# A graph mixer on eight cores: diagonal tiles loaded once, gates kept in SBUF, and new orders of work

## The edit

1. The diagonal tiles are no longer loaded a second time as part of adj's upper pieces. The one copy in the K buffer is turned by TensorE into PSUM (`turn_diagonal`, w) and added on VectorE (`add_diagonal`, w). The diagonal tiles of adj come with the lower pieces instead, for the second mixer.
2. The sigmoid writes the gates into SBUF, at the mirrored tiles' places in the adjacency buffer (`gate_place`); `times_gate` reads them there. The PSUM banks for gates go from three to two (the third holds the turned diagonal tile), and a bank is free again after the sigmoid, not after the multiplication.
3. x is loaded before the first row.
4. The three adds on GpSimd go to VectorE.
5. All orders are new, turning U included; a first sigmoid on ScalarE stands ahead of its order. The first layer norm after the first mixer has its steps in another order.

```diff
 def lower_pieces(N):
-    return [(m, p * N // 2, min(m * P, (p + 1) * N // 2)) for p in range(2) for m in range(1 + p * T // 2, T)]
+    return [(m, p * N // 2, min((m + 1) * P, (p + 1) * N // 2)) for p in range(2) for m in range(p * T // 2, T)]
+def beside_diagonal(m, lo):
+    return max(lo, (m + 1) * P)
...
-    GATES = 3
+    GATES = 2
+    DIAGONAL = 2
...
-    AIDED = [0, 1, 2]
...
-    TENSOR_ORDER = ("ggggtgggggtttttggtt01ggg10ggtgtt10gtgtgt01gtgtgt01gtggt10gtgtgt01gtgttgt10tgtggt"
-                    "tgt100gtggt10gttt000001l11111")
-    VECTOR_ORDER = ("mmaxmymaamsmaamvmbasabmammaaammmsbaammsabmaammasbmaammasbmaammasbmaammasbmaammas"
-                    "mbasmabmaammsbasbmaasmbmsabmsbsb")
-    SCALAR_ORDER = ("sssusssesqseseeesdesedesssesdsseessdeesedsseessdseesesdseeessedseeseseedssedsees"
-                    "edssedesdededd")
-    GPSIMD_ORDER = ("aaarrrrrrrrrrrrrrrr")
+    TENSOR_ORDER = ("RLRLgwgggtggggwgggtggttgggwg1gtttg0gtgwtg0gg1tgtwgt1gttg1tgwg0t0gtgw1tggtt0gtwgtg100gwtt"
+                    "t1wgt10ttwttw0101wttgtw1wtt0wt000001l1111")
+    VECTOR_ORDER = ("xRyaRwammaammawsmamvbaammsawammbamamwsaambmamawmsbamamaamwsbmaammsbawmaaammwsbmaammaswba"
+                    "mawmmsabmaswbmaawmmasbmawmawsmsbaawbsmbwsmbsb")
+    SCALAR_ORDER = ("LLUqssssesssssssUssessdesessesesdsseseedsesseedsesseesdesseedssesesdeseeedeseedeedseedsee"
+                    "eedededdd")
...
+        def gate_place(m, c):
+            return Wt[:, first_tile(m, c):TC * (c + 1), m * P:(m + 1) * P]
...
         def _(sp):
...
-                sp.dma_start(Wt[:, m, lo:hi], rows_of(upper, src, w)).then_inc(w_in[m][q], 16)
+                beside = beside_diagonal(m, lo)
+                if beside < hi:
+                    sp.dma_start(Wt[:, m, beside:hi], rows_of(upper, src, hi - beside)).then_inc(w_in[m][q], 16)
...
             sp.dma_start(u_in, U.rearrange("p (t r) -> p t r", t=T)).then_inc(u_loaded, 16)
+            sp.dma_start(xr[:, :], x).then_inc(x_in, 16)
             for m in range(T):
                 for q in range(len(w_in[m])):
                     load_row(m, q)
-                if m == 0:
-                    sp.dma_start(xr[:, :], x).then_inc(x_in, 16)
...
             def gate(u):
                 m, c = UNITS[u]
                 if u >= GATES:
-                    pe.wait_ge(k_made, u - GATES + 1)
+                    pe.wait_ge(gated, u - GATES + 1)
...
+            def turn_diagonal(m):
+                wait_unit_in(pe, m, m // TC)
+                if m:
+                    pe.wait_ge(diag_added, m)
+                nc.tensor.transpose(gates[:, DIAGONAL, 0:P], Kt[:, row_at(m):row_at(m) + P], ident[:, :])\
+                  .then_inc(diag_turned, 1)
...
-                nc.scalar.activation(gates[:, u % GATES, 0:n], gates[:, u % GATES, 0:n], ACT.Sigmoid).then_inc(gated, 1)
+                nc.scalar.activation(gate_place(m, c), by_tile(gates[:, u % GATES, 0:unit_cols(m, c)]), ACT.Sigmoid).then_inc(gated, 1)
...
+            def add_diagonal(m):
+                mine = Kt[:, row_at(m):row_at(m) + P]
+                dve.wait_ge(diag_turned, m + 1)
+                nc.vector.tensor_tensor(mine, mine, gates[:, DIAGONAL, 0:P], ALU.add).then_inc(diag_added, 1)
...
             def times_gate(u):
...
-                nc.vector.scalar_tensor_tensor(out=Kt[:, at:at + n], in0=Kt[:, at:at + n], scalar=1.0,
-                                               in1=gates[:, u % GATES, 0:n], op0=ALU.mult, op1=ALU.mult,
+                mine = by_tile(Kt[:, at:at + n])
+                nc.vector.scalar_tensor_tensor(out=mine, in0=mine, scalar=1.0, in1=gate_place(m, c), op0=ALU.mult, op1=ALU.mult,
                                                accum_out=rows[:, m, c:c + 1]).then_inc(k_made, 1)
...
             for p in range(2):
                 q = 2 * p
-                first_residual(q)
-                first_residual(q + 1)
+                first_centre(q, first_residual(q, 0, Q))
+                first_residual(q + 1, 0, Q // 2)
                 first_variance(q)
+                second_summed = first_residual(q + 1, Q // 2, Q)
                 first_relu(q)
+                first_centre(q + 1, second_summed)
                 first_variance(q + 1)
                 first_relu(q + 1)
```

More of the change, by code:

```diff
@@ L105, in turn_unit, with add_cols, adds_up_to @@
         return max(UNITS.index((m + k - 1, n // TC)) for n, m, k in TURNS[f])
-    AIDED = [0, 1, 2]
-    def aided_before(u):
-        return sum(v < u for v in AIDED)
-    TENSOR_ORDER = ("ggggtgggggtttttggtt01ggg10ggtgtt10gtgtgt01gtgtgt01gtggt10gtgtgt01gtgttgt10tgtggt"
-                    "tgt100gtggt10gttt000001l11111")
-    VECTOR_ORDER = ("mmaxmymaamsmaamvmbasabmammaaammmsbaammsabmaammasbmaammasbmaammasbmaammasbmaammas"
-                    "mbasmabmaammsbasbmaasmbmsabmsbsb")
-    SCALAR_ORDER = ("sssusssesqseseeesdesedesssesdsseessdeesedsseessdseesesdseeessedseeseseedssedsees"
-                    "edssedesdededd")
-    GPSIMD_ORDER = ("aaarrrrrrrrrrrrrrrr")
+    def add_cols(m, c):
+        return unit_cols(m, c) - (P if c == m // TC else 0)
+    def adds_up_to(u):
+        return sum(add_cols(*UNITS[v]) > 0 for v in range(u + 1))
+    TENSOR_ORDER = ("RLRLgwgggtggggwgggtggttgggwg1gtttg0gtgwtg0gg1tgtwgt1gttg1tgwg0t0gtgw1tggtt0gtwgtg100gwtt"
+                    "t1wgt10ttwttw0101wttgtw1wtt0wt000001l1111")
+    VECTOR_ORDER = ("xRyaRwammaammawsmamvbaammsawammbamamwsaambmamawmsbamamaamwsbmaammsbawmaaammwsbmaammaswba"
+                    "mawmmsabmaswbmaawmmasbmawmawsmsbaawbsmbwsmbsb")
+    SCALAR_ORDER = ("LLUqssssesssssssUssessdesessesesdsseseedsesseedsesseesdesseedssesesdeseeedeseedeedsedsee"
+                    "eedededdd")
     def in_order(order):
@@ L188, in adjacency_mixer, with by_tile @@
         cat = [early(T - 1 - side, T * P // 2).bitcast(bf16).rearrange("p (t k) -> p t k", t=T) for side in range(2)]
+        def gate_place(m, c):
+            return Wt[:, first_tile(m, c):TC * (c + 1), m * P:(m + 1) * P]
+        def by_tile(ap):
+            return ap.rearrange("p (t k) -> p t k", k=P)
         def freed(k):
@@ L214, in adjacency_mixer @@
         acc = ctx.enter_context(nc.psum_tensor("acc", [P, 2, CH], fp32))
-        gates = ctx.enter_context(nc.psum_tensor("gates", [P, GATES, CH], fp32))
+        gates = ctx.enter_context(nc.psum_tensor("gates", [P, GATES + 1, CH], fp32))
         turned = ctx.enter_context(nc.psum_tensor("turned", [P, TURNED, CH], fp32))
@@ L266, in adjacency_mixer @@
         summed = sem("summed")
-        aid_summed = sem("aid_summed")
+        diag_turned = sem("diagonal_turned")
+        diag_added = sem("diagonal_added")
         k_made = sem("k_made")
@@ L291, in adjacency_mixer, with wait_unit_in @@
         step = sem("vector_step")
-        def unit_in(m, c):
-            return w_in[m][[lo <= first_tile(m, c) * P < hi for row, lo, hi in UPPER if row == m].index(True)]
+        def wait_unit_in(engine, m, c):
+            q = [lo <= first_tile(m, c) * P < hi for row, lo, hi in UPPER if row == m].index(True)
+            lo, hi = [piece[1:] for piece in UPPER if piece[0] == m][q]
+            engine.wait_ge(w_in[m][q], 32 if beside_diagonal(m, lo) < hi else 16)
         block = ctx.enter_context(nc.Block())
@@ L317, in load_row @@
                 lo, hi = UPPER[i][1:]
-                w, src = hi - lo, sum(2 * P * (b - a) for _, a, b in UPPER[:i])
-                sp.dma_start(Wt[:, m, lo:hi], rows_of(upper, src, w)).then_inc(w_in[m][q], 16)
+                src = sum(P * (2 * b - beside_diagonal(row, a) - a) for row, a, b in UPPER[:i])
+                beside = beside_diagonal(m, lo)
+                if beside < hi:
+                    sp.dma_start(Wt[:, m, beside:hi], rows_of(upper, src, hi - beside)).then_inc(w_in[m][q], 16)
                 at = row_at(m) - m * P
-                sp.dma_start(Kt[:, at + lo:at + hi], rows_of(upper, src + P * w, w)).then_inc(w_in[m][q], 16)
+                sp.dma_start(Kt[:, at + lo:at + hi], rows_of(upper, src + P * (hi - beside), hi - lo)).then_inc(w_in[m][q], 16)
             sp.dma_start(u_in, U.rearrange("p (t r) -> p t r", t=T)).then_inc(u_loaded, 16)
+            sp.dma_start(xr[:, :], x).then_inc(x_in, 16)
             for m in range(T):
@@ L337, in load_lower @@
             def load_lower(m, p):
-                lo, hi = p * N // 2, min(m * P, (p + 1) * N // 2)
+                lo, hi = p * N // 2, min((m + 1) * P, (p + 1) * N // 2)
                 if m < T - 1:
@@ L347, in _ @@
             for p in range(2):
-                for m in range(1 + p * HT, T):
+                for m in range(p * HT, T):
                     load_lower(m, p)
@@ L360, in gate @@
                 if u >= GATES:
-                    pe.wait_ge(k_made, u - GATES + 1)
+                    pe.wait_ge(gated, u - GATES + 1)
+                if u == 0:
+                    pe.wait_ge(u_ready[1], 1)
+                    pe.wait_ge(u_ready[0], 1)
                 if u == UNITS.index((0, NC // 2)):
```

(103 more changed lines are left out.)

## The computation

```python
def _L0_gnn_ref(x, W, U, w_scale):            # W is adj, U is 2048 x 16
    Ws = 0.5 * (W + jnp.swapaxes(W, -1, -2))
    A = jax.nn.sigmoid(U @ U.T)
    K = Ws * A[None, :, :]
    deg = jnp.maximum(K.sum(axis=-1), EPS)
    d = jax.lax.rsqrt(deg)
    K = K * d[:, :, None] * d[:, None, :]
    return w_scale * jnp.einsum('bnm,bmc->bnc', K, x)

def _L1_gnn_ref(X, adj, W, b, gamma, beta):
    h = X
    for l in range(3):
        hw = jnp.einsum('bnd,de->bne', h, W[l])
        agg = jnp.einsum('bji,bjd->bid', adj, hw) + b[l]
        y = agg + h
        mu = jnp.mean(y, axis=-1, keepdims=True)
        var = jnp.mean(jnp.square(y - mu), axis=-1, keepdims=True)
        h = jax.nn.relu((y - mu) * jax.lax.rsqrt(var + EPS) * gamma[l] + beta[l])
    return h

h = jnp.maximum(_layernorm(x, axis=-1), 0.0)
x = x + _L0_gnn_ref(h, adj, L0_gnn_U, L0_gnn_w_scale)
h = jnp.maximum(_layernorm(x, axis=-1), 0.0)
x = x + _L1_gnn_ref(h, adj, L1_gnn_W, L1_gnn_b, L1_gnn_gamma, L1_gnn_beta)
```

## The kernel as it stood

| | before |
|---|---|
| time, median of 3 (lowest, highest) | 175.98 us (175.94, 176.88) |
| profiled execution: its own time | 176.15 us |
| profiled execution: span of the slowest core | 174.4 us |
| spans of the eight cores | 172.2 to 174.4 us |
| PE / DVE / ACT / POOL busy | 151.1 / 102.1 / 66.6 / 17.7 us |
| DMA: moved, mean rate | 27.47 MB, 158 GB/s |

### One profiled run, no edit

One profiled execution on the slowest core, in us unless ns is written; L12 is line 12 of the kernel. 1 busy time (PEld: TensorE's weight loads), 2 busy tenths in 40 slices (PEclk: granted clock), 3 DMA queues, 4 the chain that ended last, 5 costly groups with the idle time before them and its releaser, 6 DMA issues.

```text
span 174.4 us, 3200 instructions; the slowest of 8 cores (172.2 to 174.4 us)
## 1 busy us (share of the span) xinstructions
PE 151.1 (87%) x896; PEld 71.4 (41%) x896; DVE 102.1 (59%) x352; ACT 66.6 (38%) x226; POOL 17.7 (10%) x28
## 2 busy tenths in 40 slices
PE   0293699998999879999999999999999999999940
PEld 0261483554455433353333433433343445347620
DVE  3639989889788877175610174473047267604754
ACT  0647598795889859621300121010012110012120
POOL 2071020111116223600000000000000000000000
PEclk9999579999999999999999999999999999999995
DMA  5899999999999969999970000000000000000021
GB/s 83 276 315 311 319 339 339 331 326 291 304 313 318 302 164 245 324 323 342 319 276 2 0 2 0 4 0 0 0 4 0 0 0 2 4 0 0 4 90 30
DMA packets 13217, 27.47 MB, mean 158 GB/s; under 512 B 1936, under 2 KB 6032, under 8 KB 13200
## 3 DMA queue, kind: packets, MB, share of 16 engines
q1 hardware_dynamic: 13200, 27.27, 50.2%
HBM read 26.74 MB, written 0.52 MB: 156 GB/s over the span
## 4 chain that ended last, share of the span: by engine, by line
PE 57%; SPq 27%; DMA 7%; DVE 4%; issue 3%; ACT 1%; DVEq 0%; ACTq 0%
PE acc L436 44%; SPq L321 15%; SPq L319 11%; DMA k_upper<-upper 7%; PE gates L436 4%; PE acc L393 3%; PE turned L418 3%; PE turned L377 1%; DVE x_residual L722 1%; PE acc L396 1%; PE turned L415 1%; DVE k_upper L816 1%; SPq L328 0%; DVE k_upper L725 0%; DVE gates L704 0%
## 5 line engine op out<-in xcount | busy, mean ns | idle before, releaser
L436 PE MATMUL acc<-adjacency,k_upper 128*64 128x512 f32 (+1 forms) x384 | 76.9, 557 | 0.1
L436 PEld LDWEIGHTS acc<-adjacency,k_upper 128*64 128x64 f32 x384 | 27.3, 137 | 45.3 <-issue 43.3
L656 DVE TENSOR_TENSOR k_upper<-k_upper,adjacency 128x512 f32<-128x512 f32 (+3 forms) x37 | 21.5, 603 | 5.1 <-DMA k_upper<-upper 5.1
L511 ACT ACTIVATE adjacency<-turned 128x256 f32<-128x256 f32 (+1 forms) x64 | 22.9, 375 | 3.6 <-PE turned L377 3.4
L666 DVE SCALAR_TENSOR_TENSOR k_upper<-k_upper,gates 128x512 f32<-128x512 f32 (+3 forms) x40 | 23.3, 602 | 1.4 <-ACT gates L501 1.0
L758 DVE SCALAR_TENSOR_TENSOR k_upper<-turned,k_upper 128x64 f32<-128x64 f32 x32 | 4.9, 220 | 29.3 <-PE turned L418 29.3
L501 ACT ACTIVATE gates<-gates 128x512 f32<-128x512 f32 (+3 forms) x40 | 20.2, 525 | 4.8 <-PE gates L366 4.5
L396 PE MATMUL acc<-k_upper,degree_h 128*64 128x512 f32 (+3 forms) x80 | 21.4, 539 | 0.6 <-ACT degree_h L538 0.6
L519 ACT ACTIVATE product_out<-acc 128x512 f32<-128x512 f32 (+1 forms) x8 | 4.5, 566 | 43.6 <-PE acc L436 43.6
L377 PE MATMUL turned<-ident,k_upper 128*128 128x128 f32 x120 | 19.5, 296 | 1.3 <-DVE k_upper L666 1.3
L366 PE MATMUL gates<-u_right,u_left 128*128 128x512 bf16 (+3 forms) x40 | 14.3, 384 | 6.6 <-DVE k_upper L666 5.9
(11 more groups left out here) (76 smaller groups left out, 113.0 us busy)
## 6 DMA issues: line engine op xcount, KB each, us to landing
adjacency<-upper SPq DMA_DIRECT2D x9, 512.0 KB, 12.8
k_upper<-upper SPq DMA_DIRECT2D x9, 512.0 KB, 14.9
adjacency<-lower SPq DMA_DIRECT2D x8, 512.0 KB, 12.1
adjacency<-upper SPq DMA_DIRECT2D x7, 256.0 KB, 11.1
k_upper<-upper SPq DMA_DIRECT2D x7, 256.0 KB, 12.8
adjacency<-lower SPq DMA_DIRECT2D x2, 448.0 KB, 10.9
adjacency<-lower SPq DMA_DIRECT2D x2, 384.0 KB, 10.1
adjacency<-lower SPq DMA_DIRECT2D x2, 320.0 KB, 9.6
```

The source lines that it names most:

```text
L436: m = nc.tensor.matmul(acc_of(n)[a * C:(a + 1) * C, :], h[l][:, j * C:(j + 1) * C], Wt[:, j, c * CH + k0 * P:c * CH + k1 * P], start=(j == ...
L511: copy = nc.scalar.activation(Wt[:, n, first * P:(first + k) * P], turned[:, f % TURNED, at:at + k * P], ACT.Copy, accum_out=rows[:, n, NC ...
L656: nc.vector.tensor_tensor(Kt[:, at:at + n], Kt[:, at:at + n], Wt[:, m, lo:lo + n], ALU.add).then_inc(summed, 1)
```

## On the chip

Run time went down by 0.58%.

Over 20 executions of each, the changed kernel takes 175.24 us at the median and the kernel before 176.29 us: ratio 0.9942, 95% interval 0.9924 to 0.9960, so 1.05 us faster where 2.7 us were forecast. The same file run again on two more occasions gave 175.65 us beside 177.39 us (0.9893, 0.9851 to 0.9935) and 174.66 us beside 176.15 us (0.9908, 0.9879 to 0.9938). The kernel is faster, by 0.6 to 1.1%; between the medians lie 1.05, 1.74 and 1.49 us on the three occasions. One of the first 20 executions took 548.97 us, and the ratio leaves it out (without it the median of the changed kernel is 175.14 us); as it was also the profiled one, the profile after is that of the third occasion (an execution of 174.72 us).

The account below looks back on a forecast made before the run. It took the load stage before the first layer as the bound, with DMA full and VectorE, ScalarE and TensorE close behind. 175.98 - 2.0 (load stage) - 0.7 (behind the last load) = 173.3 us, range 170.9 to 175.7.

Parts of the forecast that it names:

- the 2.0 us booked for the load stage: Load stage before the first layer: VectorE follows the shortened upper loads by most of 3.3 us, taken as 2 us.
- the landing of the last upper piece: End of the load stage: lands at 61.9 us with the chain of waits through it; first layer's matmuls start at 78.87 us.
- by most of the 3.3 us, but not all: Load stage: 16 diagonal tiles, 1.05 MB, leave the upper loads, 3.3 us at 316 GB/s; VectorE can follow only partly.
- TensorE's 16 new transposes: Load stage: TensorE gets 16 more transposes where it is nearly full, busy 13.94 of 15 us; no time booked.
- The 0.7 us behind the stage: Between last load and first layer: residual partly off the way and one contraction fewer, together taken as 0.7 us saved.
- the second half residual: Behind the last load: a 0.91 us step, partly taken off the way to the first layer.
- one contraction fewer behind the first product: Behind the last load: one contraction fewer stands behind the leave; four records are 0.87 us.
- VectorE's account: VectorE: adds from GpSimd and 4.6 us diagonal adds, less 2.7 us saved, net 4.0 us more; against it 4.8 us load waits.
- 2.5 us forecast: Start of the kernel: work on x and first adds no longer wait for gates, so VectorE gains some 2.5 us.
- The direction: Whole kernel: faster by over 0.5% given 0.80, within 0.5% 0.11, slower by over 0.5% 0.09.

## Looking back

### Why the prediction was wrong

**The main cause.** The change took waiting off TensorE, and TensorE was busy for longer, which cost most of it again. As the mean of the eight cores, TensorE stood idle for 16.0 us before the first layer in the kernel before, and for 12.2 and 11.5 us in two traces of the changed kernel, 3.8 to 4.5 us less; but it was busy 61.8 us before that moment, and 64.9 and 64.7 us after the change, 3.0 to 3.2 us more. So the first layer started only 0.65 to 1.5 us earlier. From 26 us on TensorE, with VectorE and ScalarE close behind it in the fixed orders, is full in the changed kernel, and a load that ends earlier there finds no engine free for it; only at the start do the loads still bind. Two kernels beside it on one chip show this: the changed kernel took 174.66 us; with 4.3 MB of upper loads left out of the last twelve rows it took 174.76 us, and with 3.5 MB left out of the first four rows 173.13 us. The diagonal tiles taken from the upper loads are 1.05 MB, 3.3 us of transfer, but only four of the 16 lie in those first rows: at the rate of 1.5 us for 3.5 MB that is 0.1 us (an estimate).

**The step that failed** is the 2.0 us booked for the load stage, where 0.65 to 1.5 us came. It took the landing of the last upper piece as what sets the first layer's start, let VectorE follow that landing "by most of the 3.3 us, but not all", and gave TensorE's 16 new transposes no price, though it called TensorE nearly full. The reading of the kernel before was right as far as it went: a late load stood in the chain of waits of all eight cores, landing at 44.4 to 61.9 us. What it was worth was the error. From 26 to 62 us TensorE was idle for only 2.4 us in the kernel before, so earlier loads could give little more than that; with all 8.9 MB of transposed loads left out, 28 us of transfer, it went from 176.00 to 173.30 us, 2.7 us. With the change this idle time fell to 0.6 to 0.8 us, as hoped, and TensorE's 3.0 to 3.2 us of longer busy time stood against it. Then the late loads were no longer what bound most cores: in the two traces of the changed kernel the chain had no upper load that landed after 18 us on seven and on four cores.

**The 0.7 us behind the stage** were worth nothing, or less. They stood for the second half residual taken partly off the way to the first layer, and for one contraction fewer behind the first product. But in the kernel before, TensorE was at contractions until the first layer began (idle for at most 0.15 us just before it, on every core), so the residual was not what it waited for, and a contraction done earlier is still done by TensorE. In the changed kernel TensorE waits 0.43 us for the first relu, and the layers behind are 0.2 us longer, since ScalarE's copy of the next product comes later. The new order of the norm's steps does shorten the wait, from 1.12 to 0.43 us beside the changed kernel with the old order, but that wait came with the change; the times, 175.65 and 175.97 us, don't tell the two orders apart.

**VectorE's account** was right in its parts. 4.0 us more work were forecast, 3.3 us came (102.1 to 105.4 us). The diagonal adds took 283 ns each (0.29 us forecast), and at the start VectorE was busy 7.78 of 8 us, not 4.84, so 2.9 us earlier work against 2.5 us forecast.

**Both engines seem to cost, neither alone its busy time.** Without the diagonal adds the changed kernel took 173.97 us and without 15 of the diagonal turns 174.96 us, where the kernel before took 176.00 us. The first layer started at 74.8 and 75.4 us, against 76.2 to 77.1 us with both. So 4.6 us of adds were worth 1.4 to 2.3 us of start, and 15 of 16 turns (4.8 to 4.9 us busy for all 16) 0.8 to 1.7 us. The changed kernel itself was timed on other occasions, and one file differs by about 1 us of start between occasions, so these figures are rough; by the times, the adds cost 0.1 to 1.0 us and the turns nothing that can be told. Why the two don't add up was not tried. One reading is that the engines hand work to each other tile by tile, and what one saves the next one partly takes back. With the turns left out TensorE's busy time ahead of the first layer was 63.7 us, 1.0 us below the changed kernel's; for the other 2 us above the kernel before no run shows the source. The Trainium skill, page "Perfetto Trace Analysis", section "Identifying the Most-Contended Engine", says that matmul busy time is a bad measure of how near TensorE is to its peak, and that the busy share of the weight loads is a better one. This trace is in line with it: from 26 to 45 us matmuls are 18.65 of 19 us busy and weight loads 9.97, and the turns left out gave back far less than their busy time. That TensorE leaves no room for earlier loads is therefore taken from the late loads left out without effect, and not from its busy time alone.

**The direction** was right, in part for reasons that had no price. At the start x is loaded first and the first adds no longer wait for gates; and with the gates in SBUF a PSUM bank is free after the sigmoid. On the slowest cores TensorE's waits for a free gate bank fell from 5.9 us to 2.4 us. Up to 26 us TensorE's idle time, as the mean of the eight cores, fell from 13.0 us to 10.7 and 10.2 us. With the transposed loads left out of both, the two kernels are equal (173.07 and 173.30 us), so this better start roughly pays for the diagonal's work on the engines. That is an inference; the start's parts were not undone one by one.

### What to carry to other kernels

Before booking a saving at the last step of a chain of waits, add up the idle time, in that stage, of the engine that feeds the next stage. Here it was 2.4 us, and that is about what earlier loads could give; work added to that engine stands against it. Look at more than the slowest core, since the first layer's start differed by 2.2 us over the eight. Where an engine is busy all but a few tenths of a microsecond per stretch while the DMA queues are full too, test which one binds by leaving out loads at the beginning and at the end separately, and test it again after the change: in the kernel before the late loads bound, in the changed kernel they no longer did on most cores. Work moved from the DMA queues to engines has to be priced on each of the engines that pass the tile on, the transpose as well as the add.

### What was not expected of the hardware

The wait for the last output store is 1.4 to 1.5 us on the eight cores of the changed kernel, and 2.2 to 2.9 us in the kernel without diagonal turns, though the code there is the same. In the last microseconds the trace of the latter has one more transfer on each of the eight, of the kind `q14 instruction` (0.01 MB), which the trace of the changed kernel doesn't have there. Over the eight cores about 0.9 us more passed from the first layer's start to the end, enough to hide in the time what the trace shows at the first layer's start. That the fetch is the cause was not tried.
